# Attention probabilities transposed by DMA and VectorE instead of TensorE, their lower pieces on GpSimd

### Which function is being tuned?

```python
q = split_heads(x @ Wq + bq); k = split_heads(x @ Wk + bk); v = split_heads(x @ Wv + bv)
scores = einsum('bhqd,bhkd->bhqk', q, k) / sqrt(64) + beta * adj
scores = where(adj > 0, scores, -9e15)
probs = softmax(scores, axis=-1)
out = einsum('bhqk,bhkd->bhqd', probs, v)      # heads merged back to 768
return layernorm(x + out, axis=-1)             # no scale, no shift
```

### Which lines change?

The matmul transposes of the probabilities go. The Sync queue moves each pair's 32 x 32 blocks to their transposed places by 16 DMAs (each 32 partitions x 8 runs of 32 floats, 128 bytes), SBUF to SBUF, once both heads' exponentials are there; in the next stage VectorE transposes inside the blocks, at the head of its stage, ScalarE rounds the high piece from SBUF, and GpSimd subtracts to get the low piece. The factor 2^15 moves into the exponent's bias (`lift`). The freed PSUM bank gives the sums over keys one bank per head, and both sums now stand at the end of TensorE's stage.

```diff
@@ sync
+            def move_probs(i, hp):
+                wait_alone(sp, exp_ready, halves(i, hp, 1))
+                wait_alone(sp, p_is_turned, halves(i, hp, 0) - 1)
+                for a in range(4):
+                    for b in range(4):
+                        queries, keys = (slice(n * BLOCK, (n + 1) * BLOCK) for n in (a, b))
+                        sp.dma_start(p_mixed[keys, :, :, queries].rearrange("p h g n -> p (h g) n"),
+                                     probs[queries, :, :, keys].rearrange("p h g n -> p (h g) n"))\
+                          .then_inc(p_loaded, 16)
@@ gpsimd
+            def pT_rest(i, hp, half):
+                pool.wait_ge(pT_rounded, halves(i, hp, half))
+                pool.tensor_tensor(pT_lo[:, half, :, :].rearrange("p g n -> p (g n)"),
+                                   p_turned[:, half, :, :].rearrange("p g n -> p (g n)"),
+                                   pT_hi[:, half, :, :].rearrange("p g n -> p (g n)"),
+                                   ALU.subtract).then_inc(pT_split, 1)
@@ tensor
-            def transpose_probs(i, hp, half):
-                pe.wait_ge(exp_ready, halves(i, hp, half))
-                since(pe, pT_split, halves(i, hp, half) - 1)
-                for g in range(GB):
-                    done = pe.transpose(pT_ps[:, g * N:(g + 1) * N], probs[:, half, g, :], ident[:, :])
-                done.then_inc(pT_ready, 1)
@@ tensor, attend
-                since(pe, attn_scaled, halves(i, hp, half) - 1)
+                since(pe, attn_scaled, halves(i, hp, half) - 2)
@@ tensor, stage
-                if summed:
-                    transpose_probs(*summed, 0)
                 project(i, hp, 0, first)
-                if summed:
-                    attend(*summed, 0, spread=hp == 2 and not last)
-                    transpose_probs(*summed, 1)
                 if scored:
                     scores(*scored)
                 project(i, hp, 1, first)
                 if summed:
+                    attend(*summed, 0, spread=hp == 2 and not last)
                     attend(*summed, 1)
@@ scalar, exps
+                act.activation(lifted[:, half * GB:(half + 1) * GB], negmax[:, half * GB:(half + 1) * GB], ACT.Identity,
+                               bias=lift[:, 0:1]).then_inc(max_lifted, 1)
+                act.wait_ge(max_lifted, halves(i, hp, half))
@@ vector
+            def turn_probs(i, hp, half):
+                if half == 0:
+                    dve.wait_ge(p_loaded, i.count(PAIRS * 256, hp * 256 + 256))
+                since(dve, pT_split, halves(i, hp, half) - 2)
+                dve.transpose(p_turned[:, half, :, :].rearrange("p g n -> p (g n)"),
+                              p_mixed[:, half, :, :].rearrange("p g n -> p (g n)")).then_inc(p_is_turned, 1)
@@ vector, mask_scores
+                if half == 0:
+                    wait_alone(dve, p_loaded, i.count(PAIRS * 256, hp * 256))
@@ vector, stage (pT_lo_of is gone)
+                if summed:
+                    for half in range(2):
+                        turn_probs(*summed, half)
                 for tile in V_TILES[hp]:
                     v_rest(i, tile)
...
                 qk_out(i, hp, 0)
+                if scored:
+                    mask_scores(*scored, 0)
+                    mask_scores(*scored, 1)
...
+                qk_out(i, hp, 1)
                 if summed:
                     attn_out(*summed, 0, spread=hp == 2 and not last)
                     attn_out(*summed, 1)
```

More of the change, by code:

```diff
@@ L68, in resnorm_attention @@
     HIGHEST = 3e38
-    P_SCALE = 2.0 ** 15
+    P_LIFT = 3.99
     EXPONENT = 0x7F800000
@@ L152, in resnorm_attention @@
         probs = in_piece(0, 1024, 1024, F32, "p (h g n) -> p h g n", h=2, g=GB)
+        p_mixed = in_piece(0, 2048, 1024, F32, "p (h g n) -> p h g n", h=2, g=GB)
+        p_turned = in_piece(0, 3072, 1024, F32, "p (h g n) -> p h g n", h=2, g=GB)
         y_odd = within(C, 4, F32, "p (g d) -> p g d", g=GB)
@@ L184, in resnorm_attention @@
         negmax = sb("negmax", [P, 2 * GB])
+        lifted = sb("lifted", [P, 2 * GB])
+        lift = sb("lift", [P, 1])
         rinv = sb("rinv", [P, 2, GB])
@@ L227, in resnorm_attention @@
         score_ps = [bank("score_ps0"), bank("score_ps1")]
-        pT_ps = bank("pT_ps")
-        attn_ps = bank("attn_ps")
+        attn_ps = [bank("attn_ps0"), bank("attn_ps1")]
         ALL_AT = 512 - P
@@ L260, in resnorm_attention @@
         negmax_ready = sem("negmax_ready")
+        max_lifted = sem("max_lifted")
         exp_ready = sem("exp_ready")
-        pT_ready = sem("pT_ready")
+        p_loaded = sem("p_loaded")
+        p_is_turned = sem("p_is_turned")
         pT_rounded = sem("pT_rounded")
@@ L371, in load_y, with stage @@
                 sp.dma_start(y[1 - i.parity], x_g[i.next().index()]).then_inc(y_loaded, 16)
-            def group(i, first=False, last=False, far=True):
[L374 to L381, removed]
+            def move_probs(i, hp):
[7 more added lines that the diff above has]
+                          .then_inc(p_loaded, 16)
+            def stage(i, hp, first, last, far):
+                scored = stage_before(i, hp, 1, first)
+                if hp == PAIRS - 1 and not first:
+                    store_y(i.before())
+                if scored:
+                    move_probs(*scored)
+                if hp == 0 and not last:
+                    load_adj(i)
+                if hp == 4 and far and not last:
+                    load_next_x(i)
+                if hp == PAIRS - 1 and not last:
+                    load_y(i, first)
+            def group(i, first=False, last=False, far=True):
+                for hp in range(PAIRS):
+                    stage(i, hp, first, last, far)
             for g in range(GB):
@@ L401, in _ @@
             group(END, last=True)
+            move_probs(END, PAIRS - 1)
             for part in range(2):
@@ L433, in group @@
                     if summed:
-                        add_to_y(*summed, 0)
+                        for half in range(2):
+                            pT_rest(*summed, half)
+                    if 1 <= hp < 3:
+                        fill_y(i, range(2 * hp - 2, 2 * hp))
                     qk_rest(i, hp, 0)
@@ L437, in group @@
                     if summed:
-                        add_to_y(*summed, 1)
-                    if hp < 2:
-                        fill_y(i, range(2 * hp, 2 * hp + 2))
+                        for half in range(2):
+                            add_to_y(*summed, half)
             pool.memset(ident[:, :], 0.0).then_inc(ident_zeroed, 1)
@@ L453, in _ @@
             pool.memset(eps[:, :], EPS)
+            pool.memset(lift[:, :], P_LIFT)
             pool.memset(x_max[:, GB:GB + 1], SMALLEST)
@@ L460, in _ @@
             for hp in (PAIRS - 2, PAIRS - 1):
+                for half in range(2):
+                    pT_rest(END, hp, half)
                 for half in range(2):
@@ L519, in transpose_x @@
                 done.then_inc(proj_ready, 1)
-            def transpose_probs(i, hp, half):
-                pe.wait_ge(exp_ready, halves(i, hp, half))
-                since(pe, pT_split, halves(i, hp, half) - 1)
-                for g in range(GB):
-                    done = pe.transpose(pT_ps[:, g * N:(g + 1) * N], probs[:, half, g, :], ident[:, :])
-                done.then_inc(pT_ready, 1)
             def spread_x(i):
                 pe.wait_ge(x_step, i.count(X_STEPS, 7))
-                pe.matmul(attn_ps[:, ALL_AT:], ones_b[:, :], diag[:, 0, :], start=True, stop=True)\
+                pe.matmul(attn_ps[0][:, ALL_AT:], ones_b[:, :], diag[:, 0, :], start=True, stop=True)\
                   .then_inc(x_spread, 1)
@@ L542, in attend @@
                 for g in range(GB):
-                    to = attn_ps[:, g * VS:g * VS + HD + 1]
+                    to = attn_ps[half][:, g * VS:g * VS + HD + 1]
                     p_hi, p_lo = pT_hi[:, half, g, :], pT_lo[:, half, g, :]
@@ L560, in stage @@
                     pe.wait_ge(w_step, OTHERS_SCALED - 3)
-                    pe.matmul(attn_ps[:, :2 * P], ones_b[:, :], diag[:, 0:2, :].rearrange("p a b -> p (a b)"),
+                    pe.matmul(attn_ps[0][:, :2 * P], ones_b[:, :], diag[:, 0:2, :].rearrange("p a b -> p (a b)"),
                               start=True, stop=True).then_inc(w_spread, 1)
-                if summed:
-                    transpose_probs(*summed, 0)
                 project(i, hp, 0, first)
-                if summed:
-                    attend(*summed, 0, spread=hp == 2 and not last)
-                    transpose_probs(*summed, 1)
                 if scored:
@@ L595, in _ @@
             each_group(pe, group)
-            transpose_probs(END, PAIRS - 2, 0)
             scores(END, PAIRS - 1)
[L598 to L603, removed]
+            for hp in (PAIRS - 2, PAIRS - 1):
+                for half in range(2):
+                    attend(END, hp, half)
         @block.scalar
@@ L654, in exps @@
```

(60 more changed lines are left out.)

### What did one profiled run look like?

The page is one execution under the profiler, slowest core; times in us unless marked ns, Lnnn a source line. Parts: engine busy times, 40 slices in busy tenths (PEclk is TensorE's granted clock), DMA queues, the critical chain, the costliest instruction groups (busy, mean ns, idle before and its releaser), DMA issues.

```text
span 2794.7 us, 62634 instructions
## 1 busy us (share of the span) xinstructions
PE 2739.2 (98%) x22331; PEld 1571.5 (56%) x22331; DVE 2116.6 (76%) x6655; ACT 1274.9 (46%) x2869; POOL 985.1 (35%) x911
## 2 busy tenths in 40 slices
PE   5999999999999999999999999999999999999997
PEld 2555555555555555555555555555555555555554
DVE  7777777777777777777777777777777777777765
ACT  2544444444444444444444444444444444444434
POOL 1333333333333333333333333333333333333332
PEclk7999999999999999999999999999999999999998
DMA  6211222202222112222022221122221122220211
GB/s 182 49 32 43 73 73 73 56 24 67 73 73 73 37 37 72 73 73 69 25 54 73 73 73 44 30 73 72 73 69 32 46 73 73 73 47 27 73 47 46
DMA packets 444930, 170.83 MB, mean 61 GB/s; under 512 B 384928, under 2 KB 410528, under 8 KB 444640
## 3 DMA queue, kind: packets, MB, share of 16 engines
q1 hardware_dynamic: 444464, 166.48, 23.8%
q0 software_dynamic: 176, 0.40, 0.1%
HBM read 116.53 MB, written 50.33 MB: 60 GB/s over the span
## 4 chain that ended last, share of the span: by engine, by line
PE 97%; DVE 2%; ACT 0%; issue 0%; DMA 0%; POOL 0%; SPq 0%; POOLq 0%; DVEq 0%; ACTq 0%
PE proj_ps L477 18%; PE proj_ps L478 18%; PE proj_ps L479 18%; PE proj_ps L496 9%; PE proj_ps L495 9%; PE proj_ps L497 9%; PE pT_ps L525 6%; PE score_ps L510 5%; PE attn_ps L545 2%; PE attn_ps L547 2%; PE attn_ps L546 2%; DVE w_max L722 0%; DVE w_lo L727 0%; DMA x_in<-in_x_dram 0%; DVE v_max L722 0%
## 5 line engine op out<-in xcount | busy, mean ns | idle before, releaser
L654 ACT ACTIVATE w_raw<-w_raw,negmax 128x128 f32<-128x128 f32 x1536 | 490.5, 390 | 261.0 <-DVE negmax L927 256.9
L660 ACT ACTIVATE w_raw<-pT_ps 128x512 f16<-128x512 f32 x384 | 228.9, 596 | 671.1 <-PE pT_ps L525 671.1
L419 POOL TENSOR_TENSOR k_lo<-qk,k_hi 128x512 f16<-128x512 f32 x192 | 246.2, 1282 | 722.4 <-ACT k_hi L621 722.4
L927 DVE CUSTOM_DVE_ANT_0 w_raw<-score_ps,mask,s_back 128x128 f32<-128x128 f32 x1536 | 445.9, 347 | 36.9 <-PE score_ps L510 33.8
L477 PE MATMUL proj_ps<-xT_even,w_hi 128*128 128x512 f16 x1152 | 439.1, 381 | 6.3 <-DVE w_lo L727 6.3
L478 PE MATMUL proj_ps<-xT_even,w_hi 128*128 128x512 f16 x1152 | 438.0, 380 | 0.0
L479 PE MATMUL proj_ps<-xT_even,w_lo 128*128 128x512 f16 x1152 | 437.8, 380 | 0.0
L477 PE MATMUL proj_ps<-w_raw,w_hi 128*128 128x512 f16 x1152 | 437.6, 380 | 0.0
L478 PE MATMUL proj_ps<-w_raw,w_hi 128*128 128x512 f16 x1152 | 436.6, 379 | 0.0
L479 PE MATMUL proj_ps<-w_raw,w_lo 128*128 128x512 f16 x1152 | 436.6, 379 | 0.0
L910 DVE SCALAR_TENSOR_TENSOR v_lo<-proj_ps,v_hi 128x384 f16<-128x384 f32 x256 | 142.7, 558 | 295.7 <-ACT v_hi L628 295.1
(11 more groups left out here) (119 smaller groups left out, 5484.0 us busy)
## 6 DMA issues: line engine op xcount, KB each, us to landing
x_in<-in_x_dram SPq DMA_DIRECT2D x128, 384.0 KB, 6.8
y_even<-in_x_dram SPq DMA_DIRECT2D x16, 1536.0 KB, 8.2
w_raw<-in_x_dram SPq DMA_DIRECT2D x16, 1536.0 KB, 9.0
out_dram<-y_even SPq DMA_DIRECT2D x16, 1536.0 KB, 6.0
out_dram<-w_raw SPq DMA_DIRECT2D x15, 1536.0 KB, 6.0
adj_in<-in_adj_dram SPq DMA_DIRECT2D x32, 256.0 KB, 2.8
w_raw<-in_L_gnn_Wv_dram SPq DMA_DIRECT2D x6, 384.0 KB, 9.6
w_raw<-in_L_gnn_Wq_dram SPq DMA_DIRECT2D x6, 384.0 KB, 7.7
```

Of the source, the lines that this page charges most:

```text
L419: pool.tensor_tensor(lo[:, hp % 2, :], qk32[:, is_k, :], hi[:, hp % 2, :], ALU.subtract).then_inc(qk_ready, 1)
L654: done = act.activation(probs[:, half, g, :], probs[:, half, g, :], ACT.Exp, bias=negmax[:, at:at + 1], scale=-1.0)
L660: act.activation(pT_hi[:, half, :, :], pT_ps[:, :].rearrange("p (g n) -> p g n", n=N), ACT.Copy, scale=P_SCALE).then_inc(pT_rounded, 1)
L927: done = dve.tensor_tensor_reduce(probs[:, half, g, :], score_ps[half][:, rows], mask[:, i.parity, g, :], s_back[:, i.parity:i.parity + 1] ...
```

### How long did it take before?

| | before |
|---|---|
| profiled execution | 2796.52 us, span 2794.7 us, granted TensorE clock 0.99 |
| busy, share of the span | TensorE 98%, VectorE 76%, ScalarE 46%, GpSimd 35% |
| chain that ended last, by engine | PE 97%, DVE 2% |
| DMA | 444,930 packets, 170.83 MB; 23.8% of the 16 engines' span |
| one group, 1327.00 to 1412.30 us | 85.30 us (14.2 us a stage); VectorE busy 65.06, ScalarE 39.53, GpSimd 30.59 |

### Faster or slower?

Change in run time: +59.0%.

The kernel after the change takes 4448.18 us (median of 4 runs, 4443.33 to 4451.43), against 2796.53 before in the same runs: a ratio of 1.590, interval 1.588 to 1.593. It is slower by 1,652 us, and its time lies far above the range that was forecast, 3,050 to 3,800 us.

The account below looks back on a forecast made before the run. TensorE bounded the kernel before; after, a serial loop of 10.4 us plus 7 us of DMAs would set a 17.4 us stage. 192 stages give 3,340 us, with start and end about 3,400, range 3,050 to 3,800.

Parts of the forecast that it names:

- the loop: Each stage: landing, turn, mask, exponentials and next issue run in series, no buffer doubled; a stage takes 17.4 us.
- the rest of the loop: VectorE's and ScalarE's work in a stage (transposes, Q out, masks, exponentials, other work), without the DMAs: 10.4 us.
- the gain: On TensorE: the transposes of the probabilities taken off it, 6% of the chain, some 168 us.
- the moves hid behind TensorE: Strongest way to the other side: blocks land within 3 us, TensorE covers the loop, about 2,630 us.
- I estimate 7 us: The pair's 16 DMAs in each stage, issuing and landing together: 7 us.
- more for 16 small issues: Issuing a pair's DMAs: at least 3.7 us for 4,096 packets, plus an unstated amount for 16 small issues.

### Why was the prediction wrong in size and right in kind?

**The main cause of the loss is the issuing of 16 small DMAs in series inside each stage.** The Sync queue issues one every 0.655 us, the 16th goes out 9.8 us behind the first, and it lands 1.9 us later. VectorE stands still for it, 11.2 us on average for each of 192 pairs, 2,152.5 us in all. With the moves left out and everything else of the change kept, the kernel took 2631.5 us against 2796.5 before; with them it takes 4448.2.

**Right: the loop.** The prediction said that VectorE, waiting in order at the head of its stage, would make a serial loop of landing, turn, mask, exponentials and next issue, since neither buffer is doubled, and that this loop, not TensorE, would set the stage. It does: the chain holds 0% TensorE. With half of the DMAs the kernel took 3445.5 us, 5.22 us less a stage, which is the whole of what eight issues take on the queue (5.24). With a second buffer and the turn behind the next mask, the same 16 DMAs left the chain (1% instead of 41%) and the time fell to 3625.7 us.

**Right: the rest of the loop and the gain.** VectorE's and ScalarE's part was put at 10.4 us; over the six stages of one group it is 22.9 us of stage less 12.0 of moves, 10.9. The transposes taken off TensorE were put at 168 us from their 6% of the chain, and 2,630 us was given as the time if the moves hid behind TensorE. With no moves the kernel took 2631.5, 165 us below the kernel before. GpSimd's new subtraction, 1.2 us twice a stage, is 0% of the chain in this kernel and in the one without moves; only with the second buffer, where the sums wait for it, does it come to 9%.

**Wrong: the term "I estimate 7 us" for the DMAs.** It was priced by packets: 11.05 us for four x loads of 3,072 packets give 0.9 ns each, so 3.7 us for 4,096, then "more for 16 small issues" with no price to it, then landing, 2.8 us. That left 4.2 us for issuing. The moves measured 12.0 us, 1.9 of it landing and 10.1 issuing. The price is per DMA: with 16 DMAs of half the packets the kernel took 4408.0 us, with eight DMAs of the same total of packets 3445.5. Nor were the 11.05 us a fixed price of packets: the same four loads took 6.91 us in the kernel after. The 5.0 us missing here and 0.5 in the rest of the loop, times 192, are 1,056 us; the forecast of 3,400 was 1,048 too low. A better guide stood in the same timeline of before, in the single adjacency load of 256 KB, which held the queue for 0.37 us:

```profile
1414.50 0.37 SPq L348 DMA_DIRECT2D adj_in<-in_adj_dram  x1
```

Sixteen of those are 5.9 us, and with 2.8 us to land 8.7, still short, but on the right scale.

The page "DMA: Bandwidth & Descriptors" of the Trainium skill, section "Rules for kernel authors", says to coalesce many small transfers, since under 64 KB one mostly pays overhead. The runs agree: halving 32 KB DMAs to 16 KB took a burst of 16 only from 10.43 to 10.32 us. The same page, section "Issuing engines are not separate DMA queues", calls the sequencer's time to initiate a DMA usually small relative to the DMA itself. Here it is not small: one issue takes 0.61 us, a third of the 1.9 us from issue to landing, and in series 15 spacings come to 9.8 us ahead of the last landing; the measurement decides.

**What stays open.** No run shows why a move inside SBUF holds the queue for about 0.6 us where a plain load of 256 KB held it for 0.4. All the moves had 32 partitions, so no run shows whether a move with fewer or more would be issued at the same price. Issuing from two queues, or one DMA for several blocks, was not tried either.

### What carries over to other kernels?

Price a transfer on a serial path by the number of DMAs issued, then by landing, and by packets only when each DMA has thousands: here an issue took 0.61 us with 256 packets, and 1.7 to 2.8 us, four in a row, with 3,072. Look in the timeline of the queue for the smallest single issue and multiply, as a first guess (here 5.9 us, too low against the 10.1 measured). Before taking work off the bounding engine, write down the new round trip from buffer to buffer: where the engine that waits for a transfer is also the one that feeds it, in order and with one buffer, the whole latency is a term of every stage's loop. A gain of 165 us in 2,796 leaves 0.9 us a stage to pay with, and this round trip cost 9.5 us a stage over the kernel without the moves, more than ten times that.

### What did the runs show that I had not expected?

The clock of TensorE is another casualty, though not the cause. Windows of the kernel after (us, busy of each engine, granted clock, DMA share, GB/s): the stretch while the blocks move, the one from their landing to the next issue, and a short one soon after.

```profile
2127.80:2139.50 11.70, 6.79 (x52) 3.05 (x50) 0.00 (x0) 0.74 (x2) 2.52 (x3) 0.93 0.28 45
2139.50:2147.60 8.10, 5.20 (x37) 3.19 (x38) 7.90 (x29) 5.06 (x14) 6.59 (x5) 0.50 0.01 2
2148.10:2149.00 0.90, 0.90 (x7) 0.57 (x6) 0.83 (x5) 0.89 (x3) 0.00 (x0) 1.00 0.09 15
```

TensorE runs out of work while VectorE waits, and when it starts again, after 7.80 us, the granted clock is 0.50, the 1.2 GHz level. Its timeline shows the idle time in brackets, then V matmuls 0.32 us apart, and 0.16 us apart once the granted clock is back at 1.00, the 2.4 GHz level:

```profile
2142.39 0.28 PE L561 MATMUL attn_ps<-diag,ones_b 128*128 128x128 bf16 x1 [7.80 <-POOL w_raw L457]
...
2146.84 0.53 PE L532 MATMUL proj_ps<-w_hi,w_raw 128*128 128x384 f16 x1
2147.16 0.53 PE L533 MATMUL proj_ps<-w_lo,w_raw 128*128 128x384 f16 x1
...
2148.25 0.33 PE L534 MATMUL proj_ps<-w_hi,w_raw 128*128 128x384 f16 x1
2148.42 0.33 PE L532 MATMUL proj_ps<-w_hi,w_raw 128*128 128x384 f16 x1
```

In the kernel after the change this adds nothing to the chain, since TensorE is off it. In the kernel with a second buffer and the turn behind the next mask TensorE is 41% of the chain, at a granted clock of 0.90 over the run, and there the slow V matmuls are part of the time, some 1.7 us a stage by estimate. Its windows, in the same columns: the wait for the sums, the sums, the first 11 V matmuls, the rest of V.

```profile
2024.30:2026.70 2.40, 0.04 (x1) 0.00 (x0) 0.81 (x1) 2.12 (x5) 1.25 (x2) 1.00 1.08 170
2026.70:2028.20 1.50, 0.95 (x25) 0.84 (x26) 0.67 (x2) 0.00 (x0) 1.50 (x2) 1.00 1.13 364
2028.50:2031.70 3.20, 3.20 (x11) 1.51 (x10) 2.36 (x6) 0.00 (x0) 2.82 (x4) 0.50 1.04 347
2031.80:2035.60 3.80, 3.80 (x25) 2.31 (x24) 0.56 (x1) 0.49 (x1) 0.00 (x0) 1.00 0.31 50
```
